# Adjacency transposes by DMA instead of TensorE, and separate PSUM banks for the two kinds of sums

## The diff under test

The transposes of the adjacency in the main loop are issued as DMA transposes from SyncE, from one SBUF tensor into another; the first block's transposes, before the main loop, stay on TensorE. VectorE converts to 0xF8 instead of 0x7C and no longer copies from PSUM. The plus sums take banks 0 to 2 and the minus sums banks 3 to 5, and TensorE waits for the plus mask ahead of bank 0 and for the minus mask ahead of bank 3.

```diff
-        def group(k):
-            return acc[:, k // 3, (k % 3) * GP:(k % 3) * GP + GW]
+        def group(m, r):
+            return acc[:, 3 * m + r // 3, (r % 3) * GP:(r % 3) * GP + GW]
+        def rows_in(bank):
+            return range(3 * (bank % 3), min(3 * (bank % 3) + 3, IT))
...
                             hold(sp, nat_rdy, n * 2 + (NT + s + 3))
+                            hold(sp, plus_rdy, n * BT + 1)
+                            m2 = n + NT // 2
+                            sp.dma_start_transpose(
+                                adjT[:, (m2 // (NT // 2)) % 2, (m2 % (NT // 2)) * 2 + s, :].bitcast(u16).rearrange(
+                                    "p (i r) -> p i r", i=IT),
+                                nat[:, s, :, :].rearrange("p i j -> p (i j)").bitcast(u16)).then_inc(turned[s], 16)
                             load_raw((n + (NT // 2 + 1)) % (NI * NT // 2), s)
...
-                    m = min(3, 2 * IT - 3 * k)
-                    act.activation(accs[:, 3 * k:3 * k + m, :],
+                    first_row = IT * (k // 3) + rows_in(k)[0]
+                    m = len(rows_in(k))
+                    act.activation(accs[:, first_row:first_row + m, :],
...
+            def convert_next(n, s):
+                dve.wait_ge(raw_ld[s], n * 32 + (NT // 2 + 1) * 32)
+                dve.wait_ge(turned[s], n * 16 + 16 * (s + 1))
+                dve.tensor_scalar(nat[:, s, :, :], raw[:, s, :, :], 0.0, float(0xF8), ALU.is_gt,
+                                  ALU.mult).then_inc(nat_rdy, 1)
...
                         if tt == BT - 1:
-                            dve.wait_ge(adjT_rdy, ib * NT + (NT + 2))
+                            dve.wait_ge(turned[1], ib * (NT // 2 * 16) + 32)
...
                         if prep and q % 2 == 0:
-                            convert(n + NT // 2, q // 2)
-                        if prep and q % 2 == 1:
-                            store_T(n + (NT // 2 - 1) + q // 2, 1 - q // 2)
+                            convert_next(n, q // 2)
...
                 def at_head(g, odd):
                     hold(dve, s_ld[odd], (g // 2) * 16 + 16)
-                    hold(dve, adjT_rdy, ib * NT + (NT + 1))
+                    hold(dve, turned[0], ib * (NT // 2 * 16) + 16)
+                    hold(dve, turned[1], ib * (NT // 2 * 16) + 16)
...
-                        hold(pe, masks_rdy, n * BT + (tt + 1))
+                        hold(pe, plus_rdy, n * BT + (tt + 1))
...
                         for bank in range(6):
+                            if bank == 3:
+                                hold(pe, masks_rdy, n * BT + (tt + 1))
...
-                                for i in range(3 * bank, min(3 * bank + 3, 2 * IT)):
-                                    m = i % 2
+                                for i in rows_in(bank):
+                                    m = bank // 3
                                     mk = masks[m].rearrange("p (f b) -> p f b", b=2)
-                                    rows = mk[:, (i // 2) * P:(i // 2 + 1) * P, b].bitcast(f8)
-                                    ins = pe.matmul(group(i), rows, wts[:, 2 * k + b, m, 0:GW], start=False,
+                                    rows = mk[:, i * P:(i + 1) * P, b].bitcast(f8)
+                                    ins = pe.matmul(group(m, i), rows, wts[:, 2 * k + b, m, 0:GW], start=False,
                                                     stop=False, skip_group_check=True)
...
-                        if prep and tt % 4 == 1:
-                            transpose_adj(n + NT // 2, tt // 4)
```

More of the change, by code:

```diff
@@ L154, in gat_kernel @@
         adjT_rdy = sem("adjT_rdy")
+        turned = [sem("turned0"), sem("turned1")]
         dseq = sem("dseq")
@@ L285, in _ @@
                 sp.wait_ge(raw_ld[s], 32 * (NI * NT // 2 + 1))
+                sp.wait_ge(turned[s], 16 * ((NI - 1) * NT // 2 + 1 + s))
             sp.wait_ge(s_ld[0], 16 * (NI * H // 2 + 1))
@@ L535, in _ @@
             project(NT // 2 - 1, True)
+            store_T(NT // 2 - 1, 1)
             dve.wait_ge(sd_rdy, NR + 2)
@@ L694, in at_head @@
                     hold(dve, s_ld[odd], (g // 2) * 16 + 16)
-                    hold(dve, adjT_rdy, ib * NT + (NT + 1))
+                    hold(dve, turned[0], ib * (NT // 2 * 16) + 16)
+                    hold(dve, turned[1], ib * (NT // 2 * 16) + 16)
                 heads(dve, ib, at_head, at_body)
-            pm = accs[:, :, 0:G1].rearrange("p (r m) g -> p r m g", m=2)
+            pm = accs[:, :, 0:G1].rearrange("p (m r) g -> p r m g", m=2)
             def epilogue(g, odd, step):
@@ L708, in epilogue @@
                     dve.wait_ge(added, g + 1)
-                    dve.tensor_tensor(accs[:, :, 0:G1], accs[:, :, 0:G1],
-                                      coef[:, g, :, :].rearrange("p r m -> p (r m)").unsqueeze(2)
-                                      .broadcast_to([P, 2 * IT, G1]), ALU.mult).then_inc(scaled, 1)
+                    mp = accs[:, :, 0:G1].rearrange("p (m r) g -> p m r g", m=2)
+                    dve.tensor_tensor(mp, mp, coef[:, g, :, :].rearrange("p r m -> p m r").unsqueeze(3)
+                                      .broadcast_to([P, 2, IT, G1]), ALU.mult).then_inc(scaled, 1)
                 if step == 2:
@@ L727, in epilogue @@
                     dve.tensor_tensor(head, head, num[:, :, :], ALU.add).then_inc(fin, 1)
[L729 to L732, removed]
+            dve.wait_ge(adjT_rdy, NT + 2)
+            blocks(dve, body)
             for step in range(6):
@@ L748, in _ @@
                 pe.sem_inc(s, 16)
+            for s in range(2):
+                pe.sem_inc(turned[s], 16 * (s + 1))
             pe.wait_ge(const_rdy, 7)
@@ L795, in _ @@
             pe.wait_ge(sT_rdy, 1)
[L796 to L799, removed]
+            for bank in range(6):
+                for r in rows_in(bank):
+                    ins = pe.matmul(group(bank // 3, r), identb[:, :], oneb[:, :], start=(r % 3 == 0), stop=False,
+                                    skip_group_check=True)
+                if bank < 5:
                     ins.then_inc(bank_done, 1)
```

## The computation

```python
h = jnp.maximum(_layernorm(x, axis=-1), 0.0)
h = (h @ W).reshape(n, HEADS, OUT_DIM)
e_src = jnp.einsum('nhd,hd->nh', h, a_src)
e_dst = jnp.einsum('nhd,hd->nh', h, a_dst)
scores = leaky_relu(e_src[:, None, :] + e_dst[None, :, :], 0.2)
scores = jnp.where((adj > 0)[:, :, None], scores, -jnp.inf)
alpha = softmax(scores, axis=1)
x = x + jnp.einsum('ijh,jhd->ihd', alpha, h).reshape(n, HEADS * OUT_DIM)
```

## Where the time went without the edit

| | before |
|---|---|
| median of 3 runs (lowest to highest) | 2278.8 us (2278.09 to 2279.99) |
| the profiled execution's own time | 2276.43 us |
| span of the profiled execution | 2274.9 us |
| TensorE busy, all products and transposes | 2065.9 us (91%) |
| VectorE busy | 2053.9 us (90%) |
| ScalarE busy | 1928.0 us (85%) |
| chain that ended last: TensorE products (line 825) | 80% |
| chain that ended last: TensorE adjacency transposes (line 760) | 5% |
| VectorE copies of transposes out of PSUM (line 513), 256 of them | 176.5 us |
| VectorE conversions of the adjacency (line 507), 256 of them | 311.8 us |
| mean DMA rate over the span | 210 GB/s |

### One profiled run, no edit

The page is one execution under the profiler, slowest core; times in us unless marked ns, Lnnn a source line. Parts: engine busy times, 40 slices in busy tenths (PEclk is TensorE's granted clock), DMA queues, the critical chain, the costliest instruction groups (busy, mean ns, idle before and its releaser), DMA issues.

```text
span 2274.9 us, 95923 instructions
## 1 busy us (share of the span) xinstructions
PE 2065.9 (91%) x35416; PEld 2038.0 (90%) x35416; DVE 2053.9 (90%) x3451; ACT 1928.0 (85%) x2131; POOL 164.9 (7%) x207
## 2 busy tenths in 40 slices
PE   2770099999999999999999999999999999999998
PEld 1550099999999999999999999999999999999998
DVE  6669699999999999999999999999999999997776
ACT  1553499999999999999999999999999999999996
POOL 0002100000000000000000000000010000000000
PEclk9995599999999999999999999999999999999999
DMA  6874667776776777777677667667777667763332
GB/s 234 283 238 173 221 198 219 230 229 218 227 223 222 219 219 230 223 228 228 218 228 233 217 218 229 221 215 232 224 222 230 227 218 229 221 190 94 94 93 79
DMA packets 371225, 477.35 MB, mean 210 GB/s; under 512 B 19712, under 2 KB 284416, under 8 KB 371200
## 3 DMA queue, kind: packets, MB, share of 16 engines
q1 hardware_dynamic: 365056, 460.28, 63.6%
q0 software_dynamic: 6144, 16.79, 2.5%
HBM read 450.44 MB, written 26.54 MB: 210 GB/s over the span
## 4 chain that ended last, share of the span: by engine, by line
PE 88%; issue 4%; DVE 3%; ACT 3%; DVEq 1%; DMA 0%; POOL 0%; ACTq 0%; SPq 0%; POOLq 0%
PE acc L825 80%; PE tp L760 5%; DVE nat L507 2%; ACT accs L441 2%; PE acc L780 1%; PE acc L767 1%; ACT wslot L402 1%; DVEq L604 0%; DVE minus L483 0%; DVEq L483 0%; DVE raw L620 0%; PE acc L818 0%; ACT raw L402 0%; DMA wslot<-pack 0%; DVE plus L610 0%
## 5 line engine op out<-in xcount | busy, mean ns | idle before, releaser
L825 PE MATMUL acc<-wslot,minus 128*128 128x130 f16 x16384 | 1890.2, 220 | 0.0
L825 PE MATMUL acc<-wslot,plus 128*128 128x130 f16 x16384 | 1875.7, 220 | 0.0
L418 ACT ACTIVATE plus<-srep,hbias 128x1024 int8<-128x1024 f32 x1664 | 1755.6, 1152 | 102.3 <-PE acc L825 90.0
L825 PEld LDWEIGHTS acc<-wslot,plus 128*128 128x128 fp8e5 x16384 | 1475.6, 98 | 0.0
L825 PEld LDWEIGHTS acc<-wslot,minus 128*128 128x128 fp8e5 x16384 | 1475.3, 98 | 0.0
L657 DVE SCALAR_TENSOR_TENSOR plus<-plus,wslot,adjT 128x512 uint32<-128x512 uint32 x1024 | 724.2, 745 | 43.1 <-ACT plus L418 30.2
L665 DVE TENSOR_SCALAR minus<-plus 128x512 uint32<-128x512 uint32 x1024 | 410.9, 426 | 81.8 <-PE acc L825 80.2
L507 DVE TENSOR_SCALAR nat<-raw 128x2048 uint8<-128x2048 int32 x256 | 311.8, 1218 | 0.0
L640 DVE TENSOR_SCALAR plus<-srep,wslot 128x1024 uint8<-128x1024 f32 x384 | 291.5, 759 | 0.0
L513 DVE TENSOR_SCALAR adjT<-tp 128x1024 uint16 (+1 forms) x256 | 176.5, 689 | 19.0 <-issue 6.7
L760 PE MATMUL tp<-identb,nat 128*128 128x128 bf16 x2048 | 156.7, 219 | 26.9 <-DVE nat L507 26.9
(11 more groups left out here) (90 smaller groups left out, 464.9 us busy)
## 6 DMA issues: line engine op xcount, KB each, us to landing
raw<-in_adj_dram SPq DMA_DIRECT2D x516, 512.0 KB, 4.8
wslot<-pack SPq DMA_DIRECT2D x516, 275.0 KB, 3.0
srep<-srow SPq DMA_DIRECT2D x33, 512.0 KB, 4.5
pack<-wslot SPq DMA_DIRECT2D x16, 550.0 KB, 3.0
pack<-raw SPq DMA_DIRECT2D x16, 550.0 KB, 3.4
adjT<-in_x_dram SPq DMA_DIRECT2D x4, 2048.0 KB, 17.7
osb<-in_x_dram POOLq DMA_DIRECT2D x64, 128.0 KB, 4.1
out_dram<-osb POOLq DMA_DIRECT2D x64, 128.0 KB, 2.6
```

The lines of the kernel that those rows point to most:

```text
L418: ins = act.activation(cm[:, :, b].bitcast(mybir.dt.int8), srep[:, odd, :], ACT.Identity, bias=hbias[:, odd, r + b:r + b + 1], scale=HUGE)
L825: ins = pe.matmul(group(i), rows, wts[:, 2 * k + b, m, 0:GW], start=False, stop=False, skip_group_check=True)
```

## Measured

Faster: a run takes 4.4% less time than it did.

The changed kernel takes 2178.54 us (median of 4 runs, 2177.92 to 2180.3) against 2278.7 us before, whose median here is that of 4 runs: a ratio of 0.9561, 95% interval 0.9544 to 0.9578, or 100.2 us less. The span of its profiled execution is 2178.7 us.

What follows compares the result with a forecast made beforehand. The prediction took TensorE to bound the main loop: 2278.8 us less 112 x 0.90 = 101 us gives 2178 us, plus a few us for contention, so 2182 us, range 2168 to 2340.

Steps and rivals of the forecast that it cites:

- TensorE's own time: Main loop: TensorE runs without a gap inside a head; removing two 0.45 us transpose bursts from each of 112 passes saves 101 us.
- ScalarE could keep up: Last block, already without transposes: products at 57.0 ns each with ScalarE's masks busy 188.4 of 200 us, so a shorter pass is feasible.
- the copies' removal: VectorE, busy 1145.6 of 1200 us before, loses two copies a pass and keeps its conversions; no separate saving was given.
- No second gain from the new order of banks and waits: Main loop: ScalarE has hardly any reserve, so the new order only loosens the wait for the minus mask; no further gain.
- The sum of 2178 us: Whole kernel: 2278.8 us before, less 101 us of TensorE's transposes, gives 2178 us.
- The few us that the forecast added for contention: Whole kernel: a few us added to the 2178 us sum for contention, giving the predicted 2182 us.
- The DMA estimate: Each pass: 2 x 262 KB of transposes take 1.7 us at 315 GB/s or 3.3 us at half that; both fit.
- the 3.5 us left over: DMA engines: about 11 us of work in a pass; a pass of 14.6 us leaves 3.5 us for the transposes.
- The way to end slower that the forecast named: Small-packet transposes take 5 us a pass, DMA needs 16.1 us, loads come late: about 2340 us; chance of slower 0.30.

## Review

### Why the prediction was right

**The main cause is TensorE's own time.** The forecast said that TensorE sets the main loop and that 112 passes (eight tiles, 256 products each) lose two bursts of eight transposes of 0.45 us each, 101 us, which gave 2178 us. The kernel took 2178.54 us, 100.2 us less than the 2278.7 us before. With only the bursts put back on TensorE, and nobody reading their output, it took 2279.41 us again: 100.9 us for 224 bursts, 0.45 us each. In that kernel VectorE was still free of its copies, and won nothing by it.

**The other engines can follow.** The forecast read from the last block, which runs at 57.0 ns a product without transposes, that ScalarE could keep up. It did, at 96% of its time. VectorE was a nearer limit than the forecast said, which gave the copies' removal no price: with VectorE's copies alone put back the kernel took 2197.13 us, and VectorE was busy 98.6% of 700 to 1800 us. The change had to clear both engines; with the copies still on VectorE it brought about 81 of the 100 us.

**"No second gain from the new order of banks and waits" was wrong at the new pace.** In the new order TensorE does a tile's products with the plus mask first and waits for the minus mask only ahead of the second half; in the old order it waits for the minus mask ahead of the tile. The forecast judged these waits on the kernel before, and there it holds: with the new banks and waits alone, transposes still on TensorE, the kernel took 2279.38 us. But with the DMA transposes and the old order it took 2185.72 us, so the new order is worth 7.2 us once the passes are shorter. Weight loads that land later beside the DMA transposes are not what it makes up for in the main: with the DMA transposes left out as well, the old order still took 2184.06 us. VectorE's work on the sums of the last head delays the minus mask, and TensorE waits for it at two tiles of a head; without the DMA transposes the 28 heads that have a next block to prepare take 1650.1 us in place of the 1645.0 us of the changed kernel, and 1652.1 us with them. These differences are 0.2 to 0.3% of the time, at the edge of what the run times alone resolve; it is the traces that bear them out.

**That the sum met the time to 1 us is in part luck.** The sum of 2178 us gave the new order nothing, but it also left out the waits that the old order would have had at the shorter pass. The two cancel: the old order's 2185.72 us with DMA transposes is about 8 us above the sum, and the new order takes 7.2 of them away. The few us that the forecast added for contention, to 2182 us, were not needed: leaving the DMA transposes out, at the old order, saved 1.7 us, which is at the limit of what these runs resolve.

**The DMA estimate held, with less to spare than its middle suggested.** The forecast gave the two transposes of a pass 1.7 us at the rate of the other transfers and 3.3 us at half of it, with 3.5 us free. At nearly the same pace the DMA share is 0.76 with the DMA transposes left out and 0.98 in the changed kernel:

```profile
700.00:1800.00 1100.00, 1092.95 (x19246) 1087.60 (x19244) 1016.65 (x1685) 1057.13 (x1087) 107.18 (x95) 1.00 0.76 237
700.00:1800.00 1100.00, 1093.39 (x19309) 1090.61 (x19307) 1017.12 (x1689) 1060.21 (x1090) 102.85 (x95) 1.00 0.98 274
```

The difference is 0.22 x 14.66 = 3.2 us a pass, or 0.524 MB / 3.2 us = 164 GB/s, half of what the forecast took for the other transfers. Both are rates by the share, which adds up the times of packets that overlap: it passed 1 where every transpose was issued twice, so the 3.5 us left over were no measure of the room either. The Trainium skill, "DMA: Bandwidth & Descriptors", section "Latency and other measured facts", gives a DMA transpose an effective 261 GB/s with a non-contiguous middle dimension; an estimate by that page is 2.0 us a pass, and here the 3.2 us of the trace decide. The way to end slower that the forecast named, transposes at a third of the rate or less and about 2340 us, did not come about, but the room was small: with every transpose issued twice the kernel took 2343.98 us. There VectorE waited 171 us for packed weights in 700 to 1800 us, against 57 us; whether they came late by the order in SyncE's queue or by the transfers themselves stays open.

### What to carry to other kernels

Work that an engine with no gaps does for others is worth the time that it takes in the chain of waits when it moves elsewhere, up to where the next engine is full; look for a stretch of the same kernel that already runs without it, as the last block did here, and read the new pace from it. Then read the slack of every wait again at the new pace: a wait that costs nothing at 15.5 us a pass can cost at 14.7. Before moving work to the DMA queues, look at what else is issued in order behind it: here the weight loads were, and with each transpose issued twice they landed 5.3 us after their issue instead of 4.2, VectorE waited for them, and the kernel lost 165.4 us.

### What the runs showed of the hardware

- A DMA transpose of 262 KB from SBUF to SBUF holds SyncE's queue for 1.26 us when it is issued, against 0.35 us for a plain load of 275 KB; issued right behind another it held it for 2.59 us (all three are medians over 700 to 1800 us).
- In the median it lands 3.6 us after issue, and after 4.9 us where every one was issued twice.
- The DMA share can exceed 1 (1.07 over 1100 us), so 0.98 does not say that the engines are full; with every transpose issued twice a pass took 1.48 us longer, 16.14 us, while the packets' time in it grew by 1.07 x 16.14 - 0.98 x 14.66 = 2.9 us.
- Products that follow each other cost 56.7 ns each whether the two kinds alternate one by one, as before, or come in runs of 16, as after.
